# Gate products of 512 columns by row, a state that is not turned back, and a new order of steps, in a four-layer graph network

## The chip, the cores and the metric

One Trainium2 chip, all eight cores. Each core runs the same program on four of the 32 graphs, without talking to the others. The metric is the device time in microseconds of the slowest core. The engines are TensorE (PE, with its weight loads as PEld), VectorE (DVE), ScalarE (ACT), GpSimd (POOL) and SyncE (SP, which issues all transfers).

## The reference

The input is `x`, 32 graphs of 256 nodes with 256 features in float32, and `adj`, integer adjacency matrices of 256x256. Four layers follow one another:

```python
# layer 0: norm, attention of 8 heads with a bias from adj, residual, norm, gelu MLP of width 1024, residual
# layer 1: attention of 8 heads under the mask adj == 0, residual, norm (gamma, beta)
# layer 2: attention of one head of width 256 under the same mask, residual, norm
# layer 3, a gated graph layer; hid is layer 2's output:
mask   = (adj == label) for label in 1..4
weight = mask / (sum(mask, -1) + 1e-8)
agg    = einsum('dbmn,bnh->bmdh', weight, hid)
out    = relu(agg @ Wd.T + bd)
r = sigmoid(out @ Wri.T + bri + hid @ Wrh.T + brh)
z = sigmoid(out @ Wzi.T + bzi + hid @ Wzh.T + bzh)
n = tanh(out @ Wni.T + bni + r * (hid @ Wnh.T + bnh))
y = layer_norm((1 - z) * n + z * hid)
```

## The kernel before

A matrix of 256x256 lies in memory as two tiles of 128 partitions. For float32 precision nearly every product is made three times: each operand is split into a high and a low part (WH and WL for weights, tTh and tTl for states, hh and hl for inner values), and high x high, high x low and low x high are summed in the same PSUM bank (`products`, lines 1245, 1247 and 1252). One product of 256x256 by 256x256 is thus 12 matmuls of 128x128 weights against 256 columns, the four low ones last, behind a wait for the low half. ACT usually copies a result out of PSUM as the high half, DVE subtracts to get the low one.

The work is not a loop. The list STEPS names some 600 steps in one order, and each engine walks the list and runs those steps for which it has a function. A step is (name, graph slot 0 or 1, layer or part). So the list sets each engine's own order, semaphores do the rest, and an engine that waits holds up all that comes behind it in its order. Two graphs are under way at once; graphs 0 and 1 come first, then graphs 2 and 3 in the same slots. The last layers of the last graph use other banks and buffers ("far"), so they don't collide with the graph before.

The steps that matter here are those of layer 3. `wd` multiplies the state by the four label weights, `agg` applies the masks, `turn_out` transposes the sum on PE, ACT's `relu` and POOL's and DVE's halves follow. `gates_hid` multiplies the state by Wrh, Wzh and Wnh into banks 5, 6 and 7, `gates_out` adds relu times Wri and Wzi to banks 5 and 6 and puts the Wni product into bank 4. Here features lie on partitions (`by_feature`: weights stationary, the state moving), so that a bias is one number per partition, which ACT adds while it applies Tanh (line 868). A sigmoid is 0.5 + 0.5 tanh(x/2), so Wnh and biases are halved beforehand. POOL's `gates` rebuilds the state from its two halves (line 681) and blends it with z (684 to 690), DVE's `gates` makes the argument of n (1199, 1204), ACT's `cand` its Tanh (876), POOL or, for the last graph, DVE adds up (1215, 1218). The result lies by feature, so `turn_back` (1596) transposes it on PE into bank 6, where `stats` and `centre` of the last norm ("fin") read it. `norm` then needs a power that POOL takes (604), and SP stores.

Weights come in through two ring buffers; `split` on POOL makes their halves and frees a buffer for SP's next transfer. `masks` (1153) compares the adjacency with the four labels on DVE, `count` its row sums.

```python
def gates(s):                                       # ACT
    wait(hid_mm, "gates_out")
    for m in range(DC):
        e.activation(res[:, s, m, :], halved(bk(t, 7))[:, m, :], ACT.Identity, bias=bcol("nh", m))...
    for less, b, name, dst in ((2, 5, "r", half_f(t)[:, 1, :]), (1, 6, "z", half_f(t)[:, 0, :])):
        wait(out_mm, "gates_out", 3, less)
```

## Time and profile before

| | |
|---|---|
| time, median of 3 runs | 384.13 us (383.67 to 385.95) |
| the profiled execution's own time | 383.91 us |
| its span, slowest core (core 5) | 381.8 us; the cores lie from 374.1 to 381.8 |
| PE, PEld busy | 86%, 76% |
| DVE, ACT, POOL busy | 67%, 55%, 36% |
| granted TensorE clock, mean of core 5 | 0.938 |
| bytes read and written | 11.81 and 1.05 MB per core |

The span runs from the first to the last instruction of the slowest core; 2.1 us of the profiled execution lie outside it. Matmuls overlap, so the time that one takes is the distance between two starts, not its duration in a row. A PE busy share near 100% means that PE always has something under way. The clock is given as a share of full speed: 1.0 is 2.4 GHz and 0.5 is 1.2 GHz.

### The profile page before, as it was taken

The page shows a single profiled execution, that of the slowest core. Times are in us where ns is not written, and L with a number is a line of the kernel's source. Part 1 is how long each engine was busy: PE and PEld are TensorE (multiplying, and loading weights), DVE is VectorE, ACT ScalarE, POOL GpSimd, SP SyncE. Part 2 cuts the span into 40 slices and gives each one's busy share as a digit, 9 for nine tenths or more (in the row PEclk, how much of TensorE's full clock was granted, in tenths as well). Part 3 has the DMA queues.
Part 4 walks back from the last instruction along what each step waited for, and adds up shares of the span by engine and source line. Part 5 has one row for each costly group of instructions (what it writes and reads, how often), then busy time and mean ns, then how long its engine had stood idle before and what let it go on. Part 6 is the DMA issues. An engine that isn't in the chain of part 4 may idle for free. (4 is left out here: it accounts for less than half of the span.)

```text
span 381.8 us, 7341 instructions; the slowest of 8 cores (374.1 to 381.8 us)
## 1 busy us (share of the span) xinstructions
PE 329.6 (86%) x2670; PEld 289.8 (76%) x2670; DVE 254.3 (67%) x768; ACT 208.2 (55%) x538; POOL 138.7 (36%) x164
## 2 busy tenths in 40 slices
PE   5678879898997788999789998997999987998981
PEld 4557648887995668988669986996987667998980
DVE  3985588457547578767779859548355858675745
ACT  1366756666765463344645358666796872414330
POOL 2329873600366616635100473500230121104251
PEclk9598987999999899996999999999799998999996
DMA  6920110113022211001000000000000000000001
GB/s 167 321 94 27 58 51 15 47 29 109 3 58 82 58 55 29 2 0 30 28 2 0 30 0 2 29 2 2 0 3 2 0 2 1 3 2 0 2 0 55
DMA packets 7763, 13.32 MB, mean 35 GB/s; under 512 B 816, under 2 KB 3888, under 8 KB 7600
## 3 DMA queue, kind: packets, MB, share of 16 engines
q1 hardware_dynamic: 7728, 12.87, 11.3%
q8 instruction: 21, 0.34, 0.3%
q14 instruction: 14, 0.11, 0.1%
HBM read 11.81 MB, written 1.05 MB: 34 GB/s over the span
## 5 line engine op out<-in xcount | busy, mean ns | idle before, releaser
L783 ACT ACTIVATE S<-S,nmax 128x256 f32<-128x256 f32 x128 | 63.6, 499 | 14.4 <-DVE nmax L1051 13.9
L604 POOL TENSOR_TENSOR rstd<-rstd,power 128x2 f32<-128x2 f32 x20 | 16.2, 808 | 137.3 <-DVE rstd L996 137.3
L1051 DVE CUSTOM_DVE_ANT_0 S<-bank,nb 128x256 f32<-128x256 f32 x128 | 47.6, 419 | 12.2 <-PE bank L1382 12.0
L1245 PE MATMUL bank<-tTh,WH 128*128 128x256 f32 x176 | 50.8, 315 | 3.6 <-DVE WL L915 3.1
L1395 PE MATMUL bank<-ident,S 128*128 128x128 f32 x256 | 42.2, 286 | 8.4 <-ACT PT L753 6.3
L753 ACT ACTIVATE PT<-bank 128x512 f32<-128x512 f32 x64 | 37.7, 589 | 20.6 <-PE bank L1395 18.6
L1247 PE MATMUL bank<-tTh,WL 128*128 128x256 f32 x176 | 48.4, 302 | 0.0
L1245 PEld LDWEIGHTS bank<-tTh,WH 128*128 128x128 f32 x176 | 36.9, 210 | 7.1 <-issue 5.1
L1395 PEld LDWEIGHTS bank<-ident,S 128*128 128x128 f32 x256 | 29.2, 143 | 16.8 <-ACT PT L753 9.9
L1247 PEld LDWEIGHTS bank<-tTh,WL 128*128 128x128 f32 x176 | 37.0, 210 | 0.0
L1245 PE MATMUL bank<-WH,tTh 128*128 128x256 f32 x120 | 32.6, 303 | 2.1 <-ACT tTh L753 1.9
L661 POOL TENSOR_SCALAR hh<-hf 128x512 fp32r<-128x512 f32 x19 | 12.2, 641 | 54.8 <-ACT hf L803 25.4
L1247 PE MATMUL bank<-WL,tTh 128*128 128x256 f32 x120 | 30.8, 288 | 0.0
L1252 PE MATMUL bank<-tTl,WH 128*128 128x256 f32 x176 | 30.2, 296 | 0.0
L1100 DVE TENSOR_TENSOR hl<-hf,hh 128x512 fp32r<-128x512 f32 x19 | 15.4, 816 | 18.8 <-POOL hh L661 18.8
L1245 PEld LDWEIGHTS bank<-WH,tTh 128*128 128x128 f32 x120 | 23.3, 194 | 4.9 <-issue 2.1
L1252 PEld LDWEIGHTS bank<-tTl,WH 128*128 128x128 f32 x176 | 26.3, 205 | 0.0
L1382 PE MATMUL bank<-kh,qh 32*128 32x256 f32 x128 | 22.1, 341 | 4.5 <-DVE kl L1039 3.1
L1347 PE MATMUL bank<-ident,nx 128*128 128x128 f32 x64 | 14.0, 328 | 12.0 <-DVE nx L1023 11.9
L598 POOL TENSOR_TENSOR WL<-rc,WH 128x512 fp32r<-128x512 f32 x18 | 23.8, 1320 | 1.5
L783 ACT ACTIVATION_READ_ACCUMULATOR S<-S,nmax 128x1 f32 x128 | 24.2, 189 | 0.0
L1247 PEld LDWEIGHTS bank<-WL,tTh 128*128 128x128 f32 x120 | 23.5, 196 | 0.0
(235 smaller groups left out, 871.7 us busy)
## 6 DMA issues: line engine op xcount, KB each, us to landing
rc<-weights SPq DMA_DIRECT2D x22, 256.0 KB, 2.7
rowv<-rows SPq DMA_DIRECT2D x1, 1536.0 KB, 12.4
adjb<-adj SPq DMA_DIRECT2D x4, 256.0 KB, 2.9
xin<-x SPq DMA_DIRECT2D x4, 256.0 KB, 4.1
out<-res_y SPq DMA_DIRECT2D x4, 256.0 KB, 2.2
S<-weights SPq DMA_DIRECT2D x3, 256.0 KB, 7.7
hf<-weights SPq DMA_DIRECT2D x1, 512.0 KB, 12.6
res_y<-weights SPq DMA_DIRECT2D x1, 512.0 KB, 14.2
```

What stands on the lines that cost most here:

```text
L598: e.tensor_tensor(lo, part, f32(hi), ALU.subtract).then_inc(split_lo, 1)
L604: e.tensor_tensor(rstd[:, s, :], rstd[:, s, :], power[:, :], ALU.pow).then_inc(rstd_ok, 1)
L753: e.activation(dst, src, ACT.Copy).then_inc(done, 1)
L783: e.activation(S[:, h % SLOTS, r, :], S[:, h % SLOTS, r, :], ACT.Exp, bias=nmax[:, h % SLOTS, r:r + 1], scale=-1.0, accum_out=rsum[:, r, h ...
L1051: e.tensor_tensor_reduce(S[:, h % SLOTS, r, :], halved(h % 2)[:, r, :], nbias[s][a][:, r, :], 1.0, 3.3e38, ALU.add, ALU.min, nmax[:, h % S ...
L1100: tt(half_lo(t)[:, slot, :], half_f(t)[:, slot, :], f32(half_hi(t)[:, slot, :]), ALU.subtract).then_inc(done, 1)
L1245: e.matmul(dst, lh, rh, start=first and n == 0, stop=False, skip_group_check=True)
L1247: e.matmul(dst, *other, start=False, stop=False, skip_group_check=True)
L1252: ins = e.matmul(dst, *low, start=False, stop=last and n == len(terms) - 1, skip_group_check=True)
L1347: ins = e.transpose(halved(bk(t, 4))[:, c, r * P:r * P + P], rows[:, s, r, c * P:c * P + P], ident[:, :])
L1382: ins = e.matmul(halved(one % 2)[:, r, :], left[p:p + HD, s, c, r * P:r * P + P], right[p:p + HD, s, c, :], start=n == 0, stop=n == 2)
L1395: ins = e.transpose(halved(2)[:, k, r * P:r * P + P], S[:, h % SLOTS, r, k * P:k * P + P], ident[:, :])
```

## The change

Layer 3's gates are formed by row. The state's and relu's transposed halves become the stationary operand, and a pair of weights (Wrh and Wzh, or Wri and Wzi) moves against them side by side, 512 columns in one product: bank 5 then holds r and z of the first 128 nodes, bank 6 of the others (`both_gates`). The products with Wnh and Wni are formed by row too, 256 columns each as before. Biases now lie along the columns, so they come in as rows spread over all partitions (two new transfers, `load_rows`, and `late_rows` on DVE, which adds and halves them) and are added by DVE in the new step `lift`, four additions of 128x512 out of the banks; ACT then applies Tanh to r and z together, per half of the nodes. The state need not be rebuilt from halves: POOL's `keep_hid` copies it from the norm's output beforehand, and the input's `centre` waits for that copy. `turn_back` is gone, and the last norm reads the state from SBUF. Steps that write to the gates' banks next wait for `lift` instead of ACT's six gate steps. The whole list STEPS is in another order; below are its start and the last stage. The scratch for transfers issued by software, of which the kernel has none, is smaller.

```diff
-ROWV = ["ln1_g", "ln1_b", "ln2_g", "ln2_b", "bo0", "b2", "bo1", "bo2", "g1", "be1", "g2", "be2", "g3", "be3"]
+ROWV = ["ln1_g", "ln1_b", "ln2_g", "ln2_b", "bo0", "b2", "bo1", "bo2", "g1", "be1", "g2", "be2", "g3", "be3",
+        "bri", "bzi", "bnh", "bni", "brh", "bzh"]
+HELD = len(ROWV) - 2
...
-BAT = {"q0": 0, "q1": 2, "r": 4, "z": 6, "nh": 8}
+BAT = {"q0": 0, "q1": 2}
...
+    ("load_x", 0, 0), ("load_cols",), ("load_ln",), ("load_adj", 0, 0), ("first", "q0"), ("stats", 0, "in"),
+    ("centre", 0, "in"), ("prep_copy", 0), ("warm", 22), ("load_first", "q0"), ("load_first", "k0"), ("load_x", 1, 0),
+    ("norm", 0, "in"), ("load_first", "v0"), ("turn", 0, "in"), ("prep_edge", 0), ("prep_bias", 0), ("load_ring",),
+    ("gains",), ("first", "k0"), ("first", "v0"), ("turn_low", 0, "in"), ("first_low", "q0"), ("qk", 0, 0),
+    ("first_low", "k0"), ("count", 0), ("load_second",), ("stats", 1, "in"), ("prep_mask", 0), ("first_low", "v0"),
+    ("qk_low", 0, 0), ("load_adj", 1, 0), ("second",), ("pair", 0, 0, 0), ("split", "w2", 0), ("score", 0, 0, 0),
+    ("score", 0, 0, 1), ("split", "w1", 0), ("centre", 1, "in"), ("prep_copy", 1), ("split", "w1", 3), ("v", 0, 0),
+    ("norm", 1, "in"), ("pair", 0, 0, 1), ("turn_p", 0, 0, 0), ("score", 0, 0, 2), ("turn", 1, "in"),
+    ("turn_p", 0, 0, 1), ("score", 0, 0, 3), ("prep_bias", 1), ("residual", 0, "in"), ("pair", 0, 0, 2),
+    ("turn_p", 0, 0, 2), ("turn_low", 1, "in"), ("score", 0, 0, 4), ("score", 0, 0, 5), ("qk", 1, 0), ("prep_zero", 0),
+    ("pair", 0, 0, 3), ("keeps", 0), ("load_rows",), ("turn_p", 0, 0, 3), ("pv", 0, 0, 3), ("score", 0, 0, 6),
+    ("score", 0, 0, 7), ("turn_p", 0, 0, 4), ("turn_p", 0, 0, 6), ("recip_turn", 0, 0), ("recip", 0, 0),
...
+    ("proj", 1, "vo2"), ("turn_out", 0), ("relu", 0), ("stats", 1, "l2"), ("gates_hid", 0, "zn"), ("centre", 1, "l2"),
+    ("relu_low", 0), ("norm", 1, "l2"), ("gates_hid", 0, "r"), ("turn", 1, "l2"), ("masks", 1), ("gates_out", 0),
+    ("turn_low", 1, "l2"), ("lift", 0), ("wd_low", 1, 0), ("gates", 0), ("wd_low", 1, 1), ("wd", 1, 0), ("wd", 1, 1),
+    ("agg", 1, 0), ("wd", 1, 2), ("agg", 1, 1), ("wd_low", 1, 2), ("wd", 1, 3), ("wd_low", 1, 3), ("cand", 0),
+    ("agg", 1, 2), ("agg", 1, 3), ("gates_hid", 1, "zn"), ("turn_out", 1), ("gates_hid", 1, "r"), ("relu", 1),
+    ("keep_hid", 1), ("stats", 0, "fin"), ("relu_low", 1), ("centre", 0, "fin"), ("gates_out", 1), ("norm", 0, "fin"),
+    ("store", 0), ("lift", 1), ("gates", 1), ("cand", 1), ("stats", 1, "fin"), ("centre", 1, "fin"), ("norm", 1, "fin"),
+    ("store", 1),
...
-        rowv = sb("rowv", [P, len(ROWV), D])
+        rowv = sb("rowv", [P, HELD, D])
+        blend = sb("blend", [P, RT, D])
         bias = sb("bias", [P, DC * len(BAT)])
-        halves = sb("halves", [P, 2 * DC])
...
+        def blend_of(t):
+            return PT[:, 0, :, :] if t.far else blend[:, :, :]
...
-                e.dma_start(rowv[:, 2:, :], rows[:, 2:, :]).then_inc(rows_in, 16)
+                e.dma_start(rowv[:, 2:RAT["bri"], :], rows[:, 2:RAT["bri"], :]).then_inc(rows_in, 16)
                 for c in range(DC):
                     e.dma_start(w1_raw[c], weights[:, DAT["w1"] + c * FF:DAT["w1"] + (c + 1) * FF]).then_inc(w1_in, 16)
+            def load_rows():
+                e.dma_start(rowv[:, RAT["bri"]:HELD, :], rows[:, RAT["bri"]:HELD, :]).then_inc(late_rows_in, 16)
+                e.dma_start(blend[:, :, :], rows[:, HELD:, :]).then_inc(late_rows_in, 16)
...
+            def keep_hid(s):
+                wait(norm_ok, "norm", 2, alone=True)
+                e.tensor_scalar(flat(blend_of(t)), flat(nx[:, s, :, :]), 1.0, 0.0, ALU.mult, ALU.add).then_inc(kept_ok, 1)
             def gates(s):
-                mix, z = flat(y[:, s, :, :]), half_f(t)[:, 0, :]
-                e.tensor_tensor(mix, f32(flat(tT_hi(t)[:, 0, :, :])), f32(flat(tT_lo(t)[:, 0, :, :])), ALU.add).then_inc(mix_ok, 1)
-                wait(gate_act, "gates", 6, alone=True)
+                z = half_f(t)[:, :, D:2 * D]
+                wait(gate_act, "gates", 2)
                 e.tensor_scalar(z, z, 0.5, 0.5, ALU.mult, ALU.add).then_inc(mix_ok, 1)
-                wait(mix_ok, "gates", 4, 2)
-                e.tensor_tensor(mix, mix, z, ALU.mult).then_inc(mix_ok, 1)
-                wait(mix_ok, "gates", 4, 1)
+                wait(kept_ok, "keep_hid")
+                wait(mix_ok, "gates", 3, 2)
+                e.tensor_tensor(blend_of(t), blend_of(t), z, ALU.mult).then_inc(mix_ok, 1)
+                wait(mix_ok, "gates", 3, 1)
                 e.tensor_scalar(z, z, -1.0, 1.0, ALU.mult, ALU.add).then_inc(mix_ok, 1)
             def cand(s):
                 if t.far:
                     return
-                mix, other, n = flat(y[:, s, :, :]), half_f(t)[:, 0, :], flat(res[:, s, :, :])
                 wait(cand_ok, "cand", 2)
-                wait(mix_ok, "gates", 4)
-                e.tensor_tensor(n, n, other, ALU.mult).then_inc(mixed, 1)
+                wait(mix_ok, "gates", 3)
+                e.tensor_tensor(res[:, s, :, :], res[:, s, :, :], half_f(t)[:, :, D:2 * D], ALU.mult).then_inc(mixed, 1)
                 wait(mixed, "cand", 2, 1)
-                e.tensor_tensor(mix, mix, n, ALU.add).then_inc(mixed, 1)
+                e.tensor_tensor(y[:, s, :, :], blend_of(t), res[:, s, :, :], ALU.add).then_inc(mixed, 1)
...
-                wait(hid_mm, "gates_out")
-                for m in range(DC):
-                    e.activation(res[:, s, m, :], halved(bk(t, 7))[:, m, :], ACT.Identity, bias=bcol("nh", m)).then_inc(gate_act, 1)
-                for less, b, name, dst in ((2, 5, "r", half_f(t)[:, 1, :]), (1, 6, "z", half_f(t)[:, 0, :])):
-                    wait(out_mm, "gates_out", 3, less)
-                    for m in range(DC):
-                        e.activation(dst[:, m * D:m * D + D], halved(bk(t, b))[:, m, :], ACT.Tanh, bias=bcol(name, m),
-                                     scale=0.5).then_inc(gate_act, 1)
+                for r in range(RT):
+                    after(lift_ok, ("lift", s), 4, 3 - r)
+                    e.activation(half_f(t)[:, r, :], half_f(t)[:, r, :], ACT.Tanh, scale=0.5).then_inc(gate_act, 1)
             def cand(s):
-                wait(pre_ok, "gates", 2)
-                for m in range(DC):
-                    e.activation(res[:, s, m, :], half_f(t)[:, 1, m * D:m * D + D], ACT.Tanh, bias=col("bni", m)).then_inc(cand_ok, 1)
+                for r in range(RT):
+                    wait(pre_ok, "gates", 2, 1 - r)
+                    e.activation(res[:, s, r, :], res[:, s, r, :], ACT.Tanh).then_inc(cand_ok, 1)
...
+            def late_rows():
+                e.wait_ge(late_rows_in, 32)
+                gate = rowv[:, RAT["bri"]:RAT["bri"] + 2, :]
+                tt(gate, gate, blend[:, :, :], ALU.add).then_inc(late_rows_ok, 1)
+                tsc(row("bnh"), row("bnh"), 0.5, None, ALU.mult).then_inc(late_rows_ok, 1)
...
-                return halved(bk(t, 6)) if which == "fin" else (xin if which == "in" else y)[:, s, :, :]
+                return (xin if which == "in" else y)[:, s, :, :]
...
-                    wait(back_mm, "turn_back")
+                    wait(mixed, "cand", 2)
...
+                if which == "in" and t.recent("keep_hid"):
+                    wait(kept_ok, "keep_hid")
...
+            def lift(s):
+                e.wait_ge(late_rows_ok, 2)
+                for r in range(RT):
+                    wait(out_mm, "gates_out", 3, 2 - r)
+                    tt(half_f(t)[:, r, :], bank[:, bk(t, 5 + r), :], flat(rowv[:, RAT["bri"]:RAT["bri"] + 2, :]), ALU.add).then_inc(lift_ok, 1)
+                both = [P, RT, D]
+                tt(res[:, s, :, :], halved(bk(t, 7)), row("bnh").unsqueeze(1).to_broadcast(both), ALU.add).then_inc(lift_ok, 1)
+                wait(out_mm, "gates_out", 3)
+                tt(y[:, s, :, :], halved(bk(t, 4)), row("bni").unsqueeze(1).to_broadcast(both), ALU.add).then_inc(lift_ok, 1)
             def gates(s):
-                r, n = half_f(t)[:, 1, :], flat(res[:, s, :, :])
-                wait(gate_act, "gates", 6, 2)
-                stt(r, r, 1.0, n, ALU.add, ALU.mult).then_inc(pre_ok, 1)
-                wait(pre_ok, "gates", 2, 1)
-                wait(out_mm, "gates_out", 3)
-                tt(r, bank[:, bk(t, 4), :], r, ALU.add).then_inc(pre_ok, 1)
+                for r in range(RT):
+                    wait(gate_act, "gates", 2, 1 - r)
+                    wait(lift_ok, "lift", 4)
+                    stt(res[:, s, r, :], half_f(t)[:, r, 0:D], 1.0, res[:, s, r, :], ALU.add, ALU.mult).then_inc(pre_mul, 1)
+                    wait(pre_mul, "gates", 2, 1 - r)
+                    tt(res[:, s, r, :], res[:, s, r, :], y[:, s, r, :], ALU.add).then_inc(pre_ok, 1)
             def cand(s):
                 if not t.far:
                     return
-                mix, other, n = flat(y[:, s, :, :]), half_f(t)[:, 0, :], flat(res[:, s, :, :])
-                wait(cand_ok, "cand", 2)
-                wait(mix_ok, "gates", 4)
-                e.tensor_tensor(n, n, other, ALU.mult).then_inc(mixed, 1)
-                wait(mixed, "cand", 2, 1)
-                e.tensor_tensor(mix, mix, n, ALU.add).then_inc(mixed, 1)
+                for r in range(RT):
+                    wait(cand_ok, "cand", 2, 1 - r)
+                    wait(mix_ok, "gates", 3)
+                    tt(res[:, s, r, :], res[:, s, r, :], half_f(t)[:, r, D:2 * D], ALU.mult).then_inc(far_mul, 1)
+                    e.wait_ge(far_mul, 1 + r)
+                    tt(y[:, s, r, :], blend_of(t)[:, r, :], res[:, s, r, :], ALU.add).then_inc(mixed, 1)
...
-                if a == 0 and t.recent("gates"):
-                    wait(gate_act, "gates", 6)
+                if a == 0 and t.recent("lift"):
+                    wait(lift_ok, "lift", 4)
...
-                    by_feature(5, "rh", last=False, low_ready=turned)
+                    both_gates(0, "rh", "zh", lambda c: tT(c, 0, P), True, False, turned)
                 else:
                     after(wd_lo, ("wd_low", s, LABELS - 1))
-                    by_feature(6, "zh", last=False)
-                    by_feature(7, "nh").then_inc(hid_mm, 1)
+                    both_gates(1, "rh", "zh", lambda c: tT(c, P, P), True, False)
+                    by_row(7, "nh").then_inc(hid_mm, 1)
             def gates_out(s):
                 wait(relu_hi, "relu")
                 need("ri", "zi", "ni")
-                for b, name, fresh in ((5, "ri", False), (6, "zi", False), (4, "ni", True)):
-                    if fresh:
-                        wait(turn_lo, "turn_low")
-                    terms = [(halved(bk(t, b))[:, m, :], w2(name, c, m * P, P), (half_hi(t)[:, 0, c * D:c * D + D], half_lo(t)[:, 0, c * D:c * D + D]))
-                             for m in range(DC) for c in range(DC)]
-                    ins = products(terms, "right", (lambda: wait(relu_lo, "relu_low")) if b == 5 else None, fresh)
-                    ins.then_inc(out_mm, 1)
-            def turn_back(s):
-                wait(mixed, "cand", 2)
-                wait(qk_lo, "qk_low", 4)
-                for r in range(RT):
-                    for c in range(DC):
-                        ins = e.transpose(halved(bk(t, 6))[:, r, c * P:c * P + P], y[:, s, c, r * P:r * P + P], ident[:, :])
-                ins.then_inc(back_mm, 1)
+                def relu_T(c, r):
+                    at = c * D + r * P
+                    return half_hi(t)[:, 0, at:at + P], half_lo(t)[:, 0, at:at + P]
+                low_ready = lambda: wait(relu_lo, "relu_low")
+                both_gates(0, "ri", "zi", lambda c: relu_T(c, 0), False, True, low_ready).then_inc(out_mm, 1)
+                both_gates(1, "ri", "zi", lambda c: relu_T(c, 1), False, True).then_inc(out_mm, 1)
+                wait(turn_lo, "turn_low")
+                terms = [(halved(bk(t, 4))[:, r, :], relu_T(c, r), w2("ni", c, 0, D)) for r in range(RT) for c in range(DC)]
+                products(terms, "left").then_inc(out_mm, 1)
+            def both_gates(r, one, two, left, first, last, low_ready=None):
+                def pick(half, c):
+                    a, b = WAT[one] + c, WAT[two] + c
+                    return half[:, a:b + 1:b - a, :]
+                terms = [(halved(bk(t, 5 + r)), left(c), (pick(WH, c), pick(WL, c))) for c in range(DC)]
+                return products(terms, "left", low_ready, first, last)
...
-    nc = _bacc.Bacc("TRN2", target_bir_lowering=False, num_devices=CORES, dynamic_dma_scratch_size=4096)
+    nc = _bacc.Bacc("TRN2", target_bir_lowering=False, num_devices=CORES, dynamic_dma_scratch_size=512)
```

## Rows read from the trace of the kernel before

**Rows 1.** The page: busy time of each engine; granted TensorE clock in 40 slices.

```profile
span 381.8 us, 7341 instructions; the slowest of 8 cores (374.1 to 381.8 us)
...
PE 329.6 (86%) x2670; PEld 289.8 (76%) x2670; DVE 254.3 (67%) x768; ACT 208.2 (55%) x538; POOL 138.7 (36%) x164
...
PEclk9598987999999899996999999999799998999996
```

**Rows 2.** Windows of core 5: length, busy us per engine (instructions), clock, DMA.

```profile
120.00:160.00 40.00, 32.34 (x256) 28.13 (x255) 29.36 (x87) 20.44 (x56) 20.23 (x24) 0.96 0.14 40
160.00:200.00 40.00, 34.10 (x269) 29.51 (x269) 28.82 (x96) 19.33 (x53) 12.44 (x13) 0.91 0.05 15
200.00:240.00 40.00, 38.36 (x343) 34.51 (x342) 33.21 (x105) 24.19 (x64) 16.00 (x17) 1.00 0.02 8
```

**Rows 3.** Waits of PE, whole span: total us, times, longest us.

```profile
PE bank L1347 <- DVE nx L1023: 11.9, 10, 3.5
```

**Rows 4.** The chain that ended last, 269 to 365: start us, us, what.

```profile
269.67 0.21 PE bank L1245
...
330.94 0.12 PE bank L1245
...
332.35 0.44 PE bank L1494 x4
...
335.14 1.73 PE bank L1503 x8
...
364.14 0.45 PE bank L1556 x4
```

**Rows 5.** Groups by line and shape: names, shapes, count, busy us, mean ns, idle before.

```profile
L753 ACT ACTIVATE tTh<-bank 128x512 fp32r<-128x512 f32 x21 | 12.5, 596 | 14.2 <-PE bank L1347 12.2 <-PE bank L1503 1.8
```

**Rows 6.** Timeline from 366: start us, us, engine, line, operation, tiles, count, idle before.

```profile
366.32 0.39 PE L1245 MATMUL bank<-WH 128*128 128x256 f32 x1
...
368.11 0.87 DVE L1013 SCALAR_TENSOR_TENSOR res_y<-bank,mv,rowv 128x256 f32<-128x256 f32 x2
...
371.01 0.69 DVE L1204 TENSOR_TENSOR S<-bank,S 128x512 f32<-128x512 f32 x1 [1.39 <-PE bank L1252]
371.45 1.27 POOL L687 TENSOR_TENSOR res_y<-res_y,S 128x512 f32<-128x512 f32 x1
...
372.80 0.62 POOL L690 TENSOR_SCALAR S<-S 128x512 f32<-128x512 f32 x1
...
376.06 0.76 DVE L989 BATCH_NORM_STATS2 st<-bank 128x6 f32<-128x256 f32 x2 [0.32 <-PE bank L1596]
```

**Rows 7.** Timeline, 341 to 348.

```profile
341.00 0.64 PE L1252 MATMUL bank<-tTl,WH 128*128 128x256 f32 x4
...
345.70 1.51 DVE L1153 TENSOR_SCALAR WL<-nb 128x512 fp32r<-128x512 f32 x1
...
347.86 0.74 PE L1252 MATMUL bank<-hl,WH 128*128 128x256 f32 x4 [1.09 <-DVE hl L1100]
```

**Rows 8.** Timeline of the start.

```profile
7.15 0.75 DVE L989 BATCH_NORM_STATS2 st<-xin 128x6 f32<-128x256 f32 x2 [1.98 <-DMA xin<-x]
...
10.16 1.35 ACT L721 ACTIVATE WH<-S 128x512 fp32r<-128x512 f32 x2 [7.94 <-DMA S<-weights]
...
14.52 0.55 PE L1245 MATMUL bank<-tTh,WH 128*128 128x256 f32 x1 [3.08 <-DVE WL L915]
```

**Rows 9.** Timeline of PE near 29.

```profile
29.19 0.44 PE L1347 MATMUL bank<-ident,nx 128*128 128x128 f32 x2 [0.98 <-DVE nx L1023]
```

**Rows 10.** Timeline behind the gates of graph 0, DVE and PE.

```profile
166.55 0.69 DVE L1204 TENSOR_TENSOR hf<-bank,hf 128x512 f32<-128x512 f32 x1 [0.40 <-PE bank L1252]
...
167.38 0.39 PE L1245 MATMUL bank<-tTh,WH 128*128 128x256 f32 x1
```

**Rows 11.** Windows around a stretch of low clock.

```profile
264.00:268.00 4.00, 2.70 (x16) 2.02 (x16) 2.50 (x11) 3.11 (x9) 0.40 (x1) 0.74 0.01 2
268.00:272.00 4.00, 4.00 (x24) 3.78 (x23) 1.46 (x3) 2.42 (x7) 0.00 (x0) 0.50 0.00 0
```

More of the change, by code:

```diff
@@ new lines @@
+    ("heads", 0, 1), ("pair", 1, 1, 0), ("heads_low", 0, 1), ("score", 1, 1, 1), ("proj", 0, "o1"), ("turn_p", 1, 1, 1),
+    ("score", 1, 1, 0), ("stats", 0, "l1"), ("centre", 0, "l1"), ("turn_adj", 0), ("norm", 0, "l1"), ("pair", 1, 1, 1),
+    ("split", "wd", 2), ("turn_p", 1, 1, 0), ("turn", 0, "l1"), ("score", 1, 1, 3), ("turn_low", 0, "l1"),
+    ("load_adj", 0, 1), ("score", 1, 1, 2), ("a2", 0), ("score2", 0), ("pair", 1, 1, 2), ("keeps", 1),
+    ("turn_p", 1, 1, 2), ("turn_p2", 0), ("score", 1, 1, 5), ("turn_p", 1, 1, 3), ("load_x", 0, 1), ("masks", 0),
@@ new lines @@
+    ("prep_bias", 0), ("turn_p", 1, 1, 4), ("wd", 0, 2), ("centre", 0, "in"), ("prep_edge", 0), ("agg", 0, 0),
+    ("agg", 0, 1), ("wd_low", 0, 2), ("wd", 0, 3), ("wd_low", 0, 3), ("agg", 0, 2), ("agg", 0, 3), ("recip_turn", 1, 1),
+    ("turn_out", 0), ("norm", 0, "in"), ("split", "zi", 0), ("relu", 0), ("split", "ni", 0), ("count", 0),
+    ("gates_hid", 0, "r"), ("relu_low", 0), ("turn_p", 1, 1, 6), ("gates_hid", 0, "zn"), ("turn", 0, "in"),
+    ("turn_low", 0, "in"), ("gates_out", 0), ("lift", 0), ("gates", 0), ("pv", 1, 1, 7), ("qk", 0, 0), ("prep_mask", 0),
@@ new lines @@
+    ("turn_adj", 1), ("heads", 1, 1), ("qk_low", 0, 0), ("pair", 0, 0, 0), ("residual", 1, "x2"), ("heads_low", 1, 1),
+    ("score", 0, 0, 0), ("load_adj", 1, 1), ("score", 0, 0, 1), ("proj", 1, "o1"), ("stats", 1, "l1"),
+    ("pair", 0, 0, 1), ("cand", 0), ("turn_p", 0, 0, 1), ("centre", 1, "l1"), ("prep_copy", 1), ("v", 0, 0),
+    ("prep_zero", 0), ("norm", 1, "l1"), ("turn", 1, "l1"), ("score", 0, 0, 3), ("turn_low", 1, "l1"),
+    ("stats", 0, "fin"), ("centre", 0, "fin"), ("a2", 1), ("residual", 1, "l1"), ("score", 0, 0, 2), ("score2", 1),
@@ new lines @@
+    ("centre", 1, "in"), ("wd", 1, 1), ("score", 0, 0, 6), ("agg", 1, 0), ("wd_low", 1, 1), ("wd_low", 1, 2),
+    ("wd", 1, 2), ("score", 0, 0, 7), ("agg", 1, 1), ("recip", 0, 0), ("wd_low", 1, 3), ("wd", 1, 3), ("agg", 1, 2),
+    ("norm", 1, "in"), ("agg", 1, 3), ("turn_p", 0, 0, 6), ("gates_hid", 1, "zn"), ("turn_out", 1), ("relu", 1),
+    ("count", 1), ("gates_hid", 1, "r"), ("turn", 1, "in"), ("relu_low", 1), ("prep_zero", 1), ("turn_low", 1, "in"),
+    ("gates_out", 1), ("turn_p", 0, 0, 7), ("lift", 1), ("gates", 1), ("recip_turn", 0, 0), ("qk", 1, 0),
@@ L183 @@
+    ("store", 0), ("lift", 1), ("gates", 1), ("cand", 1), ("stats", 1, "fin"), ("centre", 1, "fin"), ("norm", 1, "fin"),
+    ("store", 1),
 ]
 LATE = ["turn_adj", "a2", "score2", "masks", "turn_p2", "z2", "z2_low", "wd", "wd_low", "agg", "turn_out",
-        "relu", "relu_low", "gates_hid", "gates_out", "gates", "cand", "turn_back"]
+        "relu", "relu_low", "gates_hid", "gates_out", "lift", "gates", "cand", "keep_hid"]
 def in_late(step):
@@ L1446, in up @@
                     wait(fold2_lo, "fold2")
[L1447 to L1449 removed]
+                if j == 0 and t.recent("lift"):
+                    wait(lift_ok, "lift", 4)
                 if j >= 2:
```

206 lines of the change are left out of this document (79 added, 127 removed), and 7 rows, old and new, of the table STEPS.

## The prediction

> **What bounds the kernel now.** I read the page's busy shares and its forty slices first: TensorE is busy for 86% of the span at a granted clock near full speed, with low slices at the start and a few later [rows 1]. Then the busy time by stretch. Where the gates of graphs 0 and 1 run, between 160 and 240, PE is busy for 72.46 of 80 us and DVE for 62.03 [rows 2]: PE sets the pace, and DVE has 18 us to spare. The waits of PE come next. The largest is for a finished layer norm (nx, DVE): ten times, 11.9 us in all [rows 3]. So time falls in three ways: less work on PE where it is dense, fewer waits for norms, a shorter chain at the end. Last I read the timeline around the lines that the diff touches.
>
> **Products.** The reset and update gates of a graph use 24 + 24 products of 256 columns; now they are 24 of 512. Columns stay the same, weight loads halve. Twelve products of 256 go from 330.94 to 332.35, so one takes 0.1175 us and two 0.235 [rows 4]. No product of 512 is in the trace. The nearest row is the fp32 product of z2, whose instructions stream twice the columns: eight in 1.73 us, 0.216 each [rows 4]. The ends are 0.235 (nothing gained; a loss is excluded, the columns being the same) and 0.21, since 256 columns take 0.21 at half clock [rows 4] and twice the columns at twice the clock can't be faster; I take 0.216, the same length of stream. That is 24 x 0.019 = 0.46 us of PE per graph.
>
> By the Trainium skill ("TensorE: Matmul & The Clock Gate", Back-to-back issue gap), a warm product starts N/2.4 + 2.5 ns after the last: 109 ns at 256 and 216 at 512, so two narrow ones cost what one wide one does. Here the wide figure agrees with 0.216; the narrow one does not, at 0.1175 [rows 4].
>
> **turn_back.** Four transposes per graph go; four like them (turn_out) take 0.45 us [rows 4]. For graphs 0 and 1, PE loses 0.46 + 0.45 = 0.91 us per graph, of which the share counts that PE is busy in, 72.46/80: 2 x 0.91 x 0.91 = **-1.6** (ends 0 and -1.8). For graph 2 I count nothing for it: after it PE waits for relu of the last graph anyway.
>
> **Vector work.** Per graph ACT loses two Identity steps and splits Tanh differently; it isn't the bound. DVE gains lift: four additions of 128x512 out of PSUM, 0.69 each [rows 6] = 2.8 us; its gate arithmetic becomes four steps of 256 (two such in 0.87, so 0.44 each [rows 6]) in place of two of 512: 0.3 more. So 3.1 us per graph, 6.2 for graphs 0 and 1, against 18 us of idle DVE [rows 2]. Ends: 0, and 6.2 if all of it stands before something that PE wants. PE's waits for norms are 11.9 us [rows 3] against 254 us of DVE work, under 5%, which is the row nearest to what a microsecond of DVE costs; with other waits for DVE I take 8%: **+0.5**. On POOL the sum of the two halves of the state becomes keep_hid, earlier and off the chain. Behind keep_hid wait the next input's centring and, on POOL, the norm's pow; both are needed by a turn several microseconds later.
>
> **New wait.** qk of the next graph (and score2, turn_adj, up) waited for ACT's six gate steps, of which none needs the ni products; now it waits for all four additions, the last of which does. In the trace the addition out of the ni bank runs from 166.55 to 167.24, and qk starts at 167.38 behind pv [rows 10]. lift's last addition has this same place, if DVE has done the first three while ni's products run; so it just fits. Ends 0 and 1.0 each; **+0.2** for both.
>
> **Last stage.** In the trace graph 2's out-products stop 1.09 us for hl, because masks (the last of four 1.51 us long) stands ahead of relu_low on DVE [rows 7]. The new order puts masks behind it, and turn_out ahead of gates_hid. From the end of proj, 341.00 and four steps = 341.5 [rows 7], PE then has turn_out 0.45, gates_hid 1.30 + 1.41 + 1.30 (six wide products are 1.30), turn 0.45 and gates_out 1.30 + 1.30 + 1.41: 8.9 us without a gap, to 350.4. Before, the four low products began at 347.86 and 24 more followed: 28 x 0.1175 = 3.3, to 351.2. **-0.8**. What is late next is norm l2 of graph 3, some 1 us later, with PE work ahead of its turn.
>
> **Last graph.** I count from the start of gates_out, 366.32; the final stats start 9.74 us later [rows 6]. New: r's and z's products end at 1.30 and 2.59, ni's at 4.00. DVE first does relu_low and graph 2's last centre and norm (0.69 + 4 x 0.44), to 2.4; the two gate additions end at 3.1 and 3.8, the two others at 5.2. Tanh of 128x512 as long as such a copy, 0.60 [rows 5], ends at 4.5. POOL: 0.62 + 1.27 + 0.62 [rows 6], to 7.0. DVE's four gate steps end at 7.0, Tanh at 7.5, and the four last steps start at 7.05 and end at 8.8. stats starts at 8.9 without transposes before it: -0.8, and -0.1 for gates_hid: **-0.9** (ends 0 and -1.6).
>
> **Start.** x is now first in SP's queue; it was third and landed at 7.15 [rows 8]. But ACT's first cast waits for q0 until 10.16, and q0 stays fifth. The norm's copy then comes between the casts, and prep_edge and the norm are off DVE before q0's low half, so qk starts near 14.0 instead of 14.52: **-0.5** (ends +1, as o0, rows and w1 now stand behind two ring loads, and -3, the lead of x). Input 1's stats come earlier, so its norm no longer ends behind scores: PE's wait of 0.98 us at 29.19 [rows 9] goes, **-0.8** (ends 0, -1.0). load_rows adds two transfers of 512 and 256 KB to SP's queue ahead of two weight refills, at a time when POOL has other splits to do: nothing; without that cover a split, and up behind it, would be late by the time that 768 KB take. late_rows adds under 1 us of DVE before up: within the 8% above.
>
> **The rest of the order** I set at nothing, with rows for both ends: one stretch of half clock at 264 to 272 follows waits of PE and costs 4 x (0.26 + 0.50) = 3.0 us of PE's time [rows 11]. An order can lose such a stretch or make one.
>
> Sum: -1.6 + 0.5 + 0.2 - 0.8 - 0.9 - 0.5 - 0.8 = -3.9 us against the profiled execution, 383.91 (span 381.8 and 2.1 around it): 380.0. That execution is 0.2 below the median of 384.13, so **380.2**.
>
> **Rivals.** (1) The order pays: one half-clock stretch less, 377. For it: the same engine waits are open to any reordering (PE is idle for 13.6 us between 120 and 200 [rows 2]). Against it: PE's sequence in the new list is nearly the old one. Chance 0.24.
> (2) A wide product costs two narrow ones, 0.235, because the step is set by columns and not by weight loads. Then the gain of 0.46 is lost on graphs 0 and 1 (0.8) and about as much in each of the last two: 380.2 + 1.7 = 382. For it: no row shows a 512-column product of this type; against it, z2's row. Chance 0.22. The Trainium skill's rule quoted above would come to nearly this time, from a faster narrow product.
> (3) DVE becomes the bound behind gates_out of graphs 0 and 1: lift holds PE's banks and heads, qk_low and scores queue behind it. Price: 6.2 in place of 0.5, 2.0 in place of 0.2, and one stretch of half clock, 3.0: 380.2 + 10.5 = 391; 388 with all but the stretch. It decides once DVE reaches lift later than the end of the r products. Against it are the 18 us of idle time. Chance 0.12.
> (4) The forecast, 0.42.
>
> **Numbers.** About 1% (3.8 us) can be told from no change. The bound for faster, 384.13 x 0.99 = 380.3, lies in the middle of the forecast's own range, 378 to 382: half of 0.42 and nearly all of rival 1 give 0.44 faster; the other half and rival 2 give 0.43 within 1%; rival 3 and a little for what I don't see, 0.13 slower. The range goes from 375.5, rival 1 with a further wait gone, to 386.5, short of rival 3.
>
> **What would show it.** Wide products 0.216 apart at full clock; no transposes after cand; PE not idle before qk behind lift; no wait for hl in graph 2's gates_out; stats 8.9 us after the last gates_out starts; qk at 14.0. Wrong if PE waits for lift for over a microsecond or if slices of low clock appear at new places.

## The result, and the profile after

The changed kernel takes 399.6 us (median of four runs, 396.3 to 402.5) against 384.9 us for the kernel before in the same comparison: a ratio of 1.037 with an interval of 1.031 to 1.043. It is **slower**, 13 us above the upper end of the predicted range. Medians below include runs that were disturbed; the ratios leave those out.

The page of the changed kernel (its slowest core), the lines that answer to [rows 1]:

```profile
span 397.8 us, 7135 instructions; the slowest of 8 cores (391.1 to 397.8 us)
...
PE 337.3 (85%) x2558; PEld 289.1 (73%) x2558; DVE 275.4 (69%) x792; ACT 206.6 (52%) x524; POOL 138.1 (35%) x164
...
PEclk9687989999998979998699986799699999899995
```

PE has 112 instructions less and is busy for longer, the clock line has new low digits (its 15th, 25th and 26th slice), and DVE has 21 us more, where the prediction's 3.1 us for each of four graphs are 12.4. The same three windows as [rows 2], here of core 6, and the waits of PE for norms and for kl over the span (total us, times, longest us), the first line answering to [rows 3]:

```profile
120.00:160.00 40.00, 32.03 (x227) 26.97 (x227) 31.04 (x88) 18.68 (x52) 17.41 (x20) 0.87 0.14 40
160.00:200.00 40.00, 33.44 (x222) 28.29 (x221) 30.90 (x88) 17.89 (x47) 16.19 (x18) 0.87 0.03 8
200.00:240.00 40.00, 36.49 (x284) 31.52 (x283) 32.63 (x97) 18.19 (x46) 9.51 (x11) 0.95 0.02 8
```

```profile
PE bank L1376 <- DVE nx L1038: 17.7, 14, 2.9
PE bank L1411 <- DVE kl L1054: 6.1, 4, 2.6
```

The granted clock of these windows was 0.96, 0.91 and 1.00 before; PE waits 17.7 us for norms in place of 11.9, and 6.1 for kl in place of 3.1. As a mean over all eight cores the span grows by 15.5 us, of which 9.9 are idle time of PE and 5.6 busy time. Time at half clock (twice the span times what the granted clock lacks to 1) grows from 40 to 57 us per core; at half clock PE's work takes nearly twice as long (0.21 us a product against 0.1175 in [rows 4]). That is one of the prediction's own signs of being wrong: low clock at new places.

Compared by the start of each pv on PE (mean of the cores), the changed kernel is 1 us ahead at 37 us and 0.7 ahead at 140. It is 3.5 us behind at 169, 7 at 201, 8 at 230 and 16 at 325, and loses nothing more to the end.

### The profile page after: what moved, and what is told of

It reads as the page before. It is cut to its first block and busy times, and to the rows that moved or that the text cites. A ratio compares the mean times of both kernels' runs of the same rounds, so it can differ in the third digit from the quotient of the medians.

```text
span 397.8 us, 7135 instructions; the slowest of 8 cores (391.1 to 397.8 us)
## 1 busy us (share of the span) xinstructions
PE 337.3 (85%) x2558; PEld 289.1 (73%) x2558; DVE 275.4 (69%) x792; ACT 206.6 (52%) x524; POOL 138.1 (35%) x164
## 3 DMA queue, kind: packets, MB, share of 16 engines
q1 hardware_dynamic: 8016, 13.65, 12.1%
## 5 line engine op out<-in xcount | busy, mean ns | idle before, releaser
L1274 PE MATMUL bank<-tTh,WH 128*128 128x256 f32 x140 | 42.8, 330 | 7.1 <-DVE WL L927 4.5
L1274 PE MATMUL bank<-WH,tTh 128*128 128x256 f32 (+1 forms) x144 | 42.5, 322 | 1.9 <-ACT tTh L769 1.7
L1424 PEld LDWEIGHTS bank<-ident,S 128*128 128x128 f32 x256 | 29.7, 147 | 15.9 <-ACT PT L769 7.8
L1276 PE MATMUL bank<-tTh,WL 128*128 128x256 f32 x140 | 40.2, 312 | 0.0
L1276 PE MATMUL bank<-WL,tTh 128*128 128x256 f32 (+1 forms) x144 | 39.8, 304 | 0.0
L674 POOL TENSOR_SCALAR hh<-hf 128x512 fp32r<-128x512 f32 x19 | 12.6, 661 | 62.9 <-ACT hf L872 34.4
L1274 PEld LDWEIGHTS bank<-WH,tTh 128*128 128x128 f32 x144 | 29.1, 202 | 5.0 <-ACT tTh L769 2.3
L1276 PEld LDWEIGHTS bank<-tTh,WL 128*128 128x128 f32 x140 | 31.3, 223 | 0.0
L1276 PEld LDWEIGHTS bank<-WL,tTh 128*128 128x128 f32 x144 | 29.3, 203 | 0.4
L1376 PE MATMUL bank<-ident,nx 128*128 128x128 f32 x64 | 14.4, 326 | 17.8 <-DVE nx L1038 17.7
L1281 PE MATMUL bank<-WH,tTl 128*128 128x256 f32 (+1 forms) x144 | 26.2, 303 | 0.0
L1376 PEld LDWEIGHTS bank<-ident,nx 128*128 128x128 f32 x64 | 7.5, 155 | 23.7 <-DVE nx L1038 23.3
L1274 PE MATMUL bank<-WH,hh 128*128 128x256 f32 (+1 forms) x88 | 24.4, 307 | 0.0
```

The lines of the kernel that those rows point to most:

```text
L674: e.tensor_scalar(half_hi(t)[:, slot, :], half_f(t)[:, slot, :], 1.0, 0.0, ALU.mult, ALU.add).then_inc(done, 1)
L1274: e.matmul(dst, lh, rh, start=first and n == 0, stop=False, skip_group_check=True)
L1276: e.matmul(dst, *other, start=False, stop=False, skip_group_check=True)
L1281: ins = e.matmul(dst, *low, start=False, stop=last and n == len(terms) - 1, skip_group_check=True)
L1376: ins = e.transpose(halved(bk(t, 4))[:, c, r * P:r * P + P], rows[:, s, r, c * P:c * P + P], ident[:, :])
L1424: ins = e.transpose(halved(2)[:, k, r * P:r * P + P], S[:, h % SLOTS, r, k * P:k * P + P], ident[:, :])
```

## The experiments

**Order or gates.** Two kernels take the change apart: e1 has the new gates in the old list of steps, e2 the old gates in the new list.

```
e1:  STEPS of before;  - ("turn_back", s)   + ("lift", s) behind gates_out, ("keep_hid", s) behind norm l2
e2:  STEPS of after;   - lift, keep_hid     + ("turn_back", s) ahead of stats fin
e4:  before's gates;   new list up to ("heads", 0, 1), then the old one
```

> The gates by row of the kernel after (wide products, lift, keep_hid, no turn_back) in the order of the kernel before; lift stands right behind gates_out, keep_hid right behind the norm of the third layer, and the first wd_low of the last graph stands behind lift of graph 2. Theory O (the new order of the steps is the cause: its waits of PE from 140 us to 257 us and the half-clock stretches that follow them): 381 to 386 us, and no new stretch of half clock between 140 and 257 us. Theory G (the gates by row are the cause in any order: 3.1 us of new VectorE work per graph behind gates_out and GpSimd beside it): 394 us or more, with waits of PE for norm and kl as in the kernel after. Between the two, 388 to 392, each has a share.

> The gates by feature of the kernel before, with turn_back, in the order of the kernel after; turn_back stands ahead of the steps of stats fin, and one centre of the final norm stands ahead of the first up of graph 2. Theory O: 396 to 401 us, with start of pv on PE 15 us or more later than before by 270 us. Theory G: 382 to 386 us.

> The gates of the kernel before; the steps up to heads of graph 0, second layer (about 140 us), in the order of the kernel after, the rest in the order of the kernel before. The new order was 1 to 2 us ahead up to there. If that lead is kept (theory O, with the loss made behind 140 us): 381 to 384 us. If the first part leaves work undone that is paid for later, or its lead is taken up by another wait: 385 us or more.

The gates alone took 384.3 us, ratio 0.9994 (0.9964 to 1.0025): no change. The order alone took 411 to 418 us in its six runs (no ratio was formed), with spans of 402 to 409: the new list is worse still for the old gates, by 10 us or more beyond what theory O gave. Part of this belongs to e2 alone: its turn_back, which the changed kernel doesn't have, waits 5.0 us for GpSimd (core 5), and in the kernel before it doesn't wait for GpSimd at all. The rest was not taken apart. The first part alone came to 0.9992 (0.9965 to 1.0020). By e1 and e4 theory O holds and G falls: **the order of the steps is the loss**, and it lies behind 140 us.

**Width of the product.**

```
- terms = [(halved(bk(t, 5 + r)), left(c), (pick(WH, c), pick(WL, c))) for c in range(DC)]
+ terms = [(halved(bk(t, 5 + r))[:, j, :], left(c), w2(name, c, 0, D)) for j, name in enumerate((one, two)) for c in range(DC)]
```

> The kernel after, with each product of 512 columns over two weights taken apart into two of 256. Theory W (a product of 512 columns takes PE as long as two of 256, 0.233 us against 2 times 0.1175 us in the traces): 399.6 us within 1 us. Rival (the wide products save PE time of some 1.4 us per graph that the trace does not show): 402 to 405 us. Rival (the wide form itself is a part of the loss, by what it holds up behind it): under 397 us.

It took 400.6 us, ratio 1.041 (1.036 to 1.047), and PE's busy time is the same (332.3 us against 332.2, mean of the cores). The timeline of the kernel after, at full clock, shows why:

```profile
383.43 0.39 PE L1274 MATMUL bank<-WH 128*128 128x512 f32 x1
...
383.66 0.40 PE L1276 MATMUL bank<-WL,WH 128*128 128x512 f32 x1
...
383.90 0.39 PE L1274 MATMUL bank<-WH 128*128 128x512 f32 x1
```

Starts are 0.235 us apart: two narrow products. Theory W holds; half the number of instructions bought nothing.

**Where in the order.** Both with the new gates: e6 has the new list up to pv(1, 1, 7) of the first pair of graphs and then the old one, e7 the reverse.

> The gates of the kernel after; its order up to pv of graph 1, second layer (168.6 us), from there the order of the kernel before, with two scores of graph 2 exchanged. The kernel after was 4.5 us behind the gates alone there, and 14 us behind at the end. Theory O2 (each stretch of the new order costs by itself): 387 to 390 us. Rival O3 (the loss comes from what the new order has left undone by then and pays for later): 394 us or more. Rival O4 (the later order alone does it, what is behind at 168 us is caught up): 384 to 386 us.

> The gates of the kernel after; the order of the kernel before up to pv of graph 1, second layer (164.1 us), from there the order of the kernel after. Theory O2: 394 to 397 us. O3: 384 to 387 us. O4: 399 us or more.

One run each: 388.2 and 399.4 us. By spans (mean of the cores) they are 3.3 and 12.6 us above the gates alone, 15.8 together, where the whole new list is 14.4 above. O3, work left undone and paid for later, falls. That each stretch costs by itself (O2) fits the spans and the first time; the second time lies in O4's range, and one run does not settle that.

**The clock.** The kernel after, with dummy transposes in PE's waits:

```
+ fills = {("turn", 0, "l2", 1): 20, ("pair", 0, 0, 2): 20, ("turn", 1, "l1", 1): 12, ("pair", 1, 0, 2): 10,
+          ("turn", 1, "norm", 2): 22, ("turn", 1, "l1", 2): 22}
+ for _ in range(fills.get(key + (t.here[step],), 0)):
+     e.transpose(bank[:, b, 0:P], ident[:, :], ident[:, :])
```

> The kernel after, with 106 dummy transposes on PE ahead of six of its waits: 20 ahead of turn l2 of graph 0 (2.6 us of wait in the kernel after), 20 ahead of the first pair of graph 2 (2.6), 12 ahead of turn l1 of graph 1 (1.6), 10 ahead of the first pair of graph 3 (1.4), 22 ahead of turn norm of graph 3 (2.9), 22 ahead of turn l1 of graph 3 (2.8). They compute nothing that is used, and take about as long as the wait that they fill (0.11 us each at the full clock). Theory O1 (the waits themselves are the smaller part; half of the loss comes from the half-clock stretches that start within some 2 us of them): half-clock time per core falls from 57 us towards the 43 us of the gates alone, and the time by some 5 to 8 us, to 391 to 395 us. Rival (the half clock has another cause, or PE is slowed by something else): 399 to 402 us, half-clock time 54 us or more.

It took 392.1 us, ratio 1.018 (1.012 to 1.024), and half-clock time fell to 37 us per core. Work that nobody needs made the kernel 7.5 us faster. Its clock line (page):

```profile
PEclk9598979999998599999999999899899999999996
```

Behind the dip in the 14th slice it stays near full clock: O1 holds, and about half of the loss comes back with the clock when the waits of 1.4 to 2.9 us are filled. That the other half is the waits themselves is the difference and not a measurement of its own. How the clock falls behind one such wait can be read in windows of the kernel after, core 0; the wait, of 2.91 us, ends at 273.75 (length, busy us per engine, clock, DMA):

```profile
272.00:274.00 2.00, 0.25 (x2) 0.20 (x2) 2.00 (x7) 1.62 (x6) 2.00 (x3) 1.00 0.00 0
274.00:276.00 2.00, 1.57 (x10) 1.06 (x10) 0.62 (x2) 0.69 (x2) 0.28 (x1) 0.67 0.00 0
276.00:278.00 2.00, 2.00 (x14) 1.78 (x13) 1.40 (x5) 0.07 (x1) 0.00 (x0) 0.50 0.03 8
```

The same core of the gates alone has a clock of 1.00 from 268 to 284.

**What makes the waits.** First by moving PE's steps: turn norm of graph 3 one pair and one turn_p later, turn l2 of graph 0 one turn_p later.

> The kernel after with two of its steps moved: turn norm of graph 3 stands behind one more pair and one more turn_p (1.9 us of PE work), turn l2 of graph 0 behind one more turn_p (0.45 us). Theory O5 (the waits of 2.9 us and 2.6 us for norm come from too little other PE work between the product and the turn that follows its norm): those waits fall to about 1.0 us and 2.1 us, and with the half clock behind them the time falls by 2.5 to 5.5 us, to 394 to 397 us. Rival (the waits move to the next step, as VectorE is what is late): 398.5 us or more.

399.65 us, ratio 1.040 (1.033 to 1.046): nothing. The wait of 2.6 us at turn l2 went down to 1.25, but that of turn norm moved to the pair that now stands ahead of it (timeline, core 2):

```profile
278.90 0.38 PE L1411 MATMUL bank<-kh,qh 32*128 32x256 f32 x2 [2.05 <-DVE nmax L1066]
```

So VectorE was late there, not only TensorE's list short of other work; O5 falls for this wait. The kernel after shows what DVE met (timeline, core 0: start us, us, engine, line, operation, count, idle before):

```profile
270.95 3.33 POOL L669 TENSOR_TENSOR res_y<-res_y,rowv 128x256 f32<-128x256 f32 x4
...
272.75 1.81 DVE L1038 SCALAR_TENSOR_TENSOR nx<-nx,rstd,rowv 128x256 f32<-128x256 f32 x2
...
273.75 0.44 PE L1376 MATMUL bank<-ident,nx 128*128 128x128 f32 x2 [2.91 <-DVE nx L1038]
```

The norm's two instructions take 1.81 us beside GpSimd's residual and 0.88 where GpSimd is still. In the old list GpSimd lies beside no norm that PE turns between 125 us and the end (core 0); in the new list it does at 141, 181, 200, 240, 273 and 313: residual at the last three, cand at 181, prep_copy, prep_bias and splits at the others. The test makes GpSimd wait, behind each rstd, until the norm has run (e15 adds the dummy transposes, 84 of them):

```
  e.tensor_tensor(rstd[:, s, :], rstd[:, s, :], power[:, :], ALU.pow).then_inc(rstd_ok, 1)
+ if which not in ("in", "fin"):
+     after(norm_ok, ("norm", s, which), 2)
```

> The kernel after with one wait more on GpSimd: after it has formed rstd for a norm (mid, l1 and l2), it waits until that norm has run before it goes on with its own steps. Theory Q (in the new order GpSimd's steps lie beside norm and block it: 0.94 to 1.49 us for one of its two instructions in place of 0.48 us): every norm mid, l1 and l2 takes 0.48 us per instruction, the waits of 2.6, 1.6 and 2.9 us for norm fall by 0.7 to 1.5 us each, and with the half clock behind them the time falls by 4 to 8 us, to 392 to 396 us. Rival (norm is late for other reasons, and the order of TensorE's steps sets the wait): 398 us or more.

> The kernel after with GpSimd held still beside the norms (mid, l1, l2) and with 84 dummy transposes on TensorE in the five waits that are left (17 ahead of turn l2 of graph 0, 20 and 10 ahead of the first pairs of graphs 2 and 3, 15 ahead of turn norm and 22 ahead of turn l1 of graph 3). If the blocking of norm and the half clock behind the remaining waits are two separate parts: 385 to 388 us, which is within 1% of the gates alone. Rival (the half clock was only the blocked norms' doing and the rest of the waits costs no clock): 389 to 391 us.

One wait more made the kernel after 9.5 us faster: 390.1 us, ratio 1.013 (1.007 to 1.019), more than the 4 to 8 expected. The same place on core 0, with the residual now behind the norm, and the norm's group by line in the kernel before, in after and in e12 (count, busy us, mean ns, idle before):

```profile
271.99 0.88 DVE L1041 SCALAR_TENSOR_TENSOR nx<-nx,rstd,rowv 128x256 f32<-128x256 f32 x2
...
272.53 1.11 PE L1379 MATMUL bank<-ident,nx 128*128 128x128 f32 x4 [1.97 <-DVE nx L1041]
...
272.95 2.79 POOL L672 TENSOR_TENSOR res_y<-res_y,rowv 128x256 f32<-128x256 f32 x4 [2.25 <-DVE nx L1041]
```

```profile
L1023 DVE SCALAR_TENSOR_TENSOR nx<-nx,rstd,rowv 128x256 f32<-128x256 f32 x32 | 18.2, 610 | 2.0 <-POOL rstd L604 2.0
```

```profile
L1038 DVE SCALAR_TENSOR_TENSOR nx<-nx,rstd,rowv 128x256 f32<-128x256 f32 x32 | 23.4, 771 | 1.3 <-POOL rstd L617 1.2
```

```profile
L1041 DVE SCALAR_TENSOR_TENSOR nx<-nx,rstd,rowv 128x256 f32<-128x256 f32 x32 | 15.4, 523 | 1.3 <-POOL rstd L617 1.2
```

With both repairs (e15) the new list takes 383.7 us, ratio 0.998 (0.996 to 1.000), and 32 us per core at half clock. Means over the cores tell what the wait on GpSimd repaired: PE's waits for norms fall from 18.4 us in the kernel after to 12.1 in e12 (12.3 in the gates alone), and all of PE's idle time from 61.8 to 55.9 (55.8 there). What is left of e12's longer span, 4.7 us, is busy time of PE, with 49 us at half clock against 43.5. So the loss is 9.5 us from GpSimd beside the norms, and the rest comes back with the clock. Theory Q holds, and the two parts (9.5 and 7.5 us by themselves, 15.9 together) nearly add. That the dummy transposes give back just what the order took is not shown: e15 came out below the 385 to 388 expected, it spends less time at half clock than the kernel before (40 us), and no run puts such transposes into the old list.

**The same wait in the kernel before.**

> The kernel before with the same wait on GpSimd, behind the rstd of every norm but the last. In the kernel before only the norms up to 125 us lie beside GpSimd's steps. Theory Q: the two waits of TensorE at 124 us (1.5 and 1.0 us) and those at 26 and 54 us fall, 1 to 4 us faster, 380 to 383 us. Rival (GpSimd's weight splits are late then and hold up the products that need them): 384 to 388 us.

Ratio 1.0006 (0.9970 to 1.0042): nothing, where theory Q gave 1 to 4 us. The wait did its work: on core 0 the norms at 26, 52 and 121 us, 1.89 to 2.24 us beside GpSimd in the kernel before, take 0.87 to 0.88, and PE's waits for norms fall from 12.3 to 9.1 us (mean of the cores). But the rival came true as well. GpSimd stands 11.1 us for one norm (core 0), its weight splits come late, and PE waits 5.5 us (mean) for the low half of a weight, at 152 and 161, where the kernel before never waits for a half from GpSimd.

**What the new gates cost VectorE.** All three in the old list. e8 leaves out lift's two additions for r and z; e10 holds GpSimd's gate steps back until VectorE's are done; e9 lets ScalarE put the bias rows into the banks.

```
e8:   - tt(half_f(t)[:, r, :], bank[:, bk(t, 5 + r), :], bias rows of r and z, ALU.add)
e10:  + if not t.far: wait(pre_ok, "gates", 2)           # GpSimd, ahead of z
e9:   + e.activation(halved(bk(t, b)), src, ACT.Copy)    # ScalarE, four banks; lift is gone
      + tt(res[:, s, r, :], halved(bk(t, 4))[:, r, :], res[:, s, r, :], ALU.add)
```

> The gates by row in the order of the kernel before, without the two additions of the bias rows to r and z (the sigmoids read the product's bank; these biases are left out of the result): VectorE has 2 times 0.69 us less per graph. Theory D (the new VectorE work of lift takes back what the gates by row save, so that the gates alone came out even): 1 to 2.5 us faster than the gates alone, 382 to 383.5 us. Rival (VectorE is not what holds it, the wait only moves to the sigmoids): 384 to 385 us.

> The gates by row in the order of the kernel before; in graphs 0 to 2 GpSimd begins its three operations on the gate z only when VectorE has finished its two products and two additions (one wait more on GpSimd). In the gates alone one of these additions (both inputs in SBUF) took 1.40 us beside GpSimd's product and 0.42 us without it, a product 0.83 against 0.43 us. Theory P (VectorE is blocked by GpSimd there): the four operations take 1.7 us together in place of 3.1, the wait of the next pair for kl falls from 1.7 us to under 1 us, and the time by 1 to 3 us, to 381.5 to 383.5 us. Rival (they take as long without GpSimd beside them, or the delay of GpSimd costs as much): 384 to 386 us.

> The gates by row in the order of the kernel before, but lift is gone: ScalarE copies each bias row into the product's bank ahead of the product (four copies of 128x512 per graph, some 0.6 us each), the products add to it, the sigmoids and the two VectorE steps of the gates read the banks. VectorE has four additions of 0.69 us less per graph, and its last addition no longer has both inputs in SBUF. Theory D (lift's VectorE work and the blocking of VectorE beside GpSimd take back what the gates by row save; leaving out two of the four additions came to 380.9 us): 377 to 381 us, faster than both kernels. Rival (the four copies on ScalarE come onto the chain ahead of the gates, or hold up the softmax): 382 to 386 us.

Without the two additions, and so without these biases in the result: 380.9 us, ratio 0.990 (0.983 to 0.997). 5.5 us less work on VectorE (8 additions of 0.69) gave 3.4 us, more than theory D expected, though the intervals of the two ratios allow 1 to 7; that the sigmoids no longer stand behind an addition is in it too. e10 did what it was to do to the instructions. The gates alone first, then e10 (timelines, core 0):

```profile
168.18 0.36 PE L1273 MATMUL bank<-tTh,WH 128*128 128x256 f32 x1 [0.87 <-DVE res_y L1220]
168.37 1.36 POOL L706 TENSOR_TENSOR blend<-blend,hf 128x512 f32<-128x512 f32 x1 [0.15 <-POOL hf L701]
168.61 1.40 DVE L1232 TENSOR_TENSOR res_y<-res_y 128x256 f32<-128x256 f32 x1
...
170.80 0.42 DVE L1232 TENSOR_TENSOR res_y<-res_y 128x256 f32<-128x256 f32 x1
...
173.44 0.38 PE L1410 MATMUL bank<-kh,qh 32*128 32x256 f32 x2 [1.74 <-DVE kl L1053]
```

```profile
167.29 0.42 DVE L1235 TENSOR_TENSOR res_y<-res_y 128x256 f32<-128x256 f32 x1
...
168.08 0.42 DVE L1235 TENSOR_TENSOR res_y<-res_y 128x256 f32<-128x256 f32 x1
...
171.78 0.38 PE L1413 MATMUL bank<-kh,qh 32*128 32x256 f32 x2 [1.41 <-DVE kl L1056]
```

The addition takes 1.40 us beside GpSimd's product and 0.42 without it, and the wait for kl falls from 1.74 to 1.41, not under 1. The time, 0.998 (0.995 to 1.002), can't be told from that of the gates alone: the blocking is shown, what it is worth there is not.

e9 took 381.2 us, ratio 0.992 (0.989 to 0.995), at the edge of theory D's range. In it part of the bias of n is lost: each of the four transposes that used that bank ahead of ScalarE's copy opens a group of its own, and the products then overwrite part of what the copy put there. e14 makes the four one group and adds the wait of e13:

> The gates by row in the order of the kernel before without lift (ScalarE puts the bias rows into the banks ahead of the products, as in e9_seed; the four transposes into the bank of ni are now one group, so that nothing of its bias row is overwritten), and with the wait on GpSimd. If theories D and Q both hold their gains add: 377 to 380 us, the fastest of all. Rival (they fall on the same waits, or GpSimd's delay costs): 381 to 383 us.

It computes the same as the kernel before and took 381.4 us, ratio 0.994 (0.9905 to 0.9976): 0.6% less than the kernel before, a small gain with its interval below 1. The two gains did not add. PE waits 5.2 us (mean of the cores) for late weight halves here too, as in e13; e9's repaired bank without the wait on GpSimd was not run. Among its groups by line the copies are 16 of 599 ns, and the norms have the length that they have without GpSimd:

```profile
L908 ACT ACTIVATE bank<-rowv 128x512 f32<-128x512 f32 x16 | 9.3, 599 | 4.5 <-DVE res_y L1222 2.3 <-DVE tTl L1066 2.0
...
L1059 DVE SCALAR_TENSOR_TENSOR nx<-nx,rstd,rowv 128x256 f32<-128x256 f32 x32 | 14.1, 480 | 2.0 <-POOL rstd L619 2.0
```

**The last stage.** New gates in the old list up to the last pv, then the new list.

> The gates by row in the order of the kernel before up to the last pv (310 us), from there the order of the kernel after. By the prediction's steps for the last stage (masks behind relu_low 0.8 us, an earlier start of the last statistics 0.9 us) 382.5 us. By the traces (from the last pv to the end the kernel after takes 68.7 us and the gates alone 69.7 us): 383.3 us. Rival (nothing): 384.3 us.

385.0 us, ratio 1.003 (1.000 to 1.006): no gain, the rival. This tests the order alone; what the new gates by themselves do in the last graph is in both kernels.

## Why the prediction was wrong

**The rest of the order, set at nothing: the step that failed.** It is worth some 15 us. The prediction compared PE's own sequence, found it nearly the old one, and took the one half-clock stretch of [rows 11] as the size of what an order can do. It did not look at what stands on GpSimd beside each norm, though it counted ten waits for norms in [rows 3]. The steps that moved there (residual, cand, prep_copy, prep_bias, split) are off the critical path and were costed at nothing; they lengthened the instruction that PE waits for (0.88 us for a norm became 1.2 to 2.8), and time at half clock followed the longer waits. Rival 1 had the place right and the sign wrong; rival 3 had the slow side right, but its cause, lift, was neither the cause nor the size.

**Products: rival 2's step.** 0.235 us against the 0.216 taken from z2, so nothing gained there instead of 0.46 us per graph. z2's row was no neighbour: its instructions have shapes of 256 columns in the trace, and their type is another. The Trainium skill's figure for 512 columns ("TensorE: Matmul & The Clock Gate", Back-to-back issue gap), 216 ns, which it gives for a product by itself, does not hold for this stream, where starts are 235 ns apart.

**Vector work, 0.5 us at 8%: mis-sized.** By e8 the additions behind gates_out cost some 60% of their length, with the wide interval given there. The waits for norms were likely the wrong row for this: in the gates alone they stay at 12.3 us (mean of the cores), while the next pairs' waits for kl grow from 3.1 to 4.3 (core 0).

**New wait for lift, 0.2: mis-sized.** qk waits 0.87 us for the last addition in the gates alone, once per graph. The gates alone come out even; which term took what turn_back saves was not separated further.

**Last stage and last graph, 0.8 and 0.9: no gain.** The order did what was said (no wait for hl in graph 2's out-products), and yet the time did not fall (e16). In the last graph stats starts 10.2 us after gates_out, not 8.9, and 9.74 before [rows 6]. The timeline of the kernel after:

```profile
381.74 0.50 PE L1274 MATMUL bank<-WH 128*128 128x512 f32 x1 [0.35 <-POOL WH L674]
...
387.23 1.26 POOL L707 TENSOR_TENSOR PT<-PT,S 128x512 f32<-128x512 f32 x1 [0.15 <-POOL S L702]
387.25 1.52 DVE L1230 SCALAR_TENSOR_TENSOR res_y<-S,res_y 128x256 f32<-128x256 f32 x1
...
391.94 0.75 DVE L1001 BATCH_NORM_STATS2 st<-res_y 128x6 f32<-128x256 f32 x2
```

The first of the four gate steps was to take 0.44 us and takes 1.52 beside GpSimd's product: the same blocking, and nearly the whole difference of 1.3.

**Start, 0.5: right in sign, somewhat better** (qk at 13.29 us, forecast 14.0). **Norm of input 1, 0.8: not gained**; PE still waits 0.97 us, now at 26.15. The prediction took scores to be what holds this norm up; in the kernel after its two instructions take 2.24 us beside GpSimd's split (core 6).

## What to carry to other kernels

Before costing a moved step at nothing because its engine is idle, lay it beside what the other engines do in its new place: on VectorE, ask of each instruction that something waits for whether both its inputs are in SBUF, and keep GpSimd still beside it, by a wait if need be. Then ask what GpSimd's own next steps hold up: in the old list the same wait cost about what it gave. A list of steps can be repaired more cheaply than rewritten: one wait gave back 9.5 us, dummy work in the remaining waits most of the rest. And when many small waits grow, look at the clock line; a microsecond or two of waiting was followed here by several microseconds of half clock.

## What the hardware showed

VectorE and GpSimd block each other by where the operands lie. An addition of 128x256 with both inputs in SBUF took 0.42 us alone and 1.40 beside GpSimd; one instruction of the norm 0.48 and up to 1.49. GpSimd's residual took 3.33 us beside the norm and 2.79 behind it. lift's last addition, with one input in PSUM, took 0.68 us beside GpSimd's step of the gate (gates alone, core 0), and 0.69 at other places. The Trainium skill states this ("SBUF — State Buffer", Who interferes with whom): a VectorE instruction with two inputs in SBUF contends with a GpSimd instruction that reads SBUF, one with at most one such input, outside the modes that use both ports, does not. By that rule the last addition of the old gates, which read a bank, was safe, and that of the new ones is not. The trace agrees: 0.69 us beside GpSimd in the kernel before, 1.40 in the gates alone.

ScalarE can put a bias into a PSUM bank for products to add to, for 0.60 us per 128x512, if the last group of PE there covered the whole bank. The Trainium skill ("PSUM — Partial Sum Buffer", The four PSUM rules) says why: only TensorE marks an element as written, a product that opens a group clears the marks of the bank, and one that doesn't overwrites an element that isn't marked. e9 lost its rows that way and e14 kept them.
